# Casting transfers for the upper 16-bit halves, counts over three PSUM banks and new orders in the lead of a two-layer graph kernel

### Which function is being tuned?

```python
def reference(x, adj, W1, b1, W2, b2, Wq, Wk, Wv):
    h = relu(layernorm(x))
    # layer 0: the 16 first neighbours of each node (top_k of the mask), mean, two dense layers
    _, idx = top_k(adj.astype(float32), 16)
    hidden = h + sum(h[idx], axis=1) / 16
    x = x + relu(hidden @ W1 + b1) @ W2 + b2
    # layer 1: attention over the neighbours of the transposed mask
    h = relu(layernorm(x))
    q, k, v = h @ Wq.T, h @ Wk.T, h @ Wv.T
    attn = softmax(where(adj.T, q @ k.T, -1e30))
    return x + where(adj.T, attn, 0) @ v
```

### What does the change do?

- The upper halves of the five weights come by converting transfers that GpSimd issues from the float32 weights in memory; the float32 weights are loaded as before for the lower halves. VectorE's casts go, and its `w_low(0)` and `w_low(1)` move behind `hid_low(0)`.
- The upper halves of the features of the first seven chunks (`CAST`) come by converting transfers from one place in SBUF to another, two under way at most; ScalarE casts only the last.
- Counts of block 0 go over three banks (one matmul more for each tile) and row counts over three buffers.
- TensorE takes three chunk sums between the last counts, and turns pads and reach behind the last chunk and the self sums of block 0.
- VectorE and ScalarE follow new orders in the lead; a square root at the start of ScalarE's list loads its table.

```diff
+COUNTS = 3
+BANKS = 3
+CAST = 7
...
+        counts_ps = ps[:, 1:1 + BANKS, :]
...
+            for n, w in enumerate((W1, W2, Wq, Wk, WvT)):
+                pool.dma_start(w_split[n][0], w.rearrange("(c p) n -> p c n", p=P)).then_inc(w_hi[n], 16)
+
+            for i in range(CAST):
+                pool.wait_ge(ln0_h_done, i + 1)
+                if i >= 2:
+                    pool.wait_ge(h_cast[i % 2], 16 * (i // 2))
+                c = FIRST[i]
+                pool.dma_start(h_hi[:, c * E:(c + 1) * E, :], h_f[i % LN]).then_inc(h_cast[i % 2], 16)
...
-                    dve.wait_ge(tile_counted, (c + 1) * E + 2)
+                    dve.wait_ge(tile_counted, min((c + 1) * E + BANKS, NB * E))
...
             def split_h(i):
-                dve.wait_ge(h_hi_ready, i + 1)
+                if i < CAST:
+                    dve.wait_ge(h_cast[i % 2], 16 * (i // 2 + 1))
+                else:
+                    dve.wait_ge(h_hi_ready, i - CAST + 1)
...
             def w_low(n):
                 dve.wait_ge(w_loaded[n], 16)
-                nc.vector.tensor_copy(w_split[n][0], w_f[n]).then_inc(w_hi, 1)
-                dve.wait_ge(w_hi, n + 1)
+                dve.wait_ge(w_hi[n], 16)
                 nc.vector.tensor_tensor(w_split[n][1], w_f[n], w_split[n][0], ALU.subtract).then_inc(w_lo, 1)
...
             scan(0, 0)
             ln0_a(0)
+            ln0_b(0)
             scan(0, 1)
             scan(0, 2)
-            ln0_b(0)
             ln0_a(2)
             pick(0, 0)
+            split_h(0)
+            ln0_b(2)
             pick(0, 1)
             scan_all(1)
-            ln0_b(2)
             pick(0, 2)
+            ln0_a(4)
+            split_h(1)
             pick(0, 3)
+            scan_all(2)
+            split_h(2)
+            ln0_b(4)
             pick(0, 4)
+            ln0_a(6)
+            split_h(3)
             pick(0, 5)
+            split_h(4)
+            ln0_b(6)
             pick(0, 6)
             pick(0, 7)
             pad_first()
-            split_h(0)
-            split_h(1)
-            ln0_a(4)
-            scan(2, 0)
-            split_h(2)
-            ln0_b(4)
-            scan(2, 1)
-            scan(2, 2)
-            split_h(3)
-            ln0_a(6)
-            scan(3, 0)
-            split_h(4)
-            ln0_b(6)
-            scan(3, 1)
-            scan(3, 2)
             split_h(5)
-            w_low(0)
-            w_low(1)
+            scan_all(3)
             split_h(6)
+            split_h(7)
             pad_rows(1)
-            split_h(7)
...
             hid_low(0)
+            w_low(0)
+            w_low(1)
             pick(1, 2)
...
             act.wait_ge(dve_consts, 1)
+            nc.scalar.activation(std[:, LN, 0:1], eps_col[:], ACT.Sqrt)
...
             ln0_std(0)
+            ln0_h(0)
             near_first(3)
+            ln0_std(2)
             near_first(4)
-            ln0_std(2)
+            ln0_h(1)
             near_first(5)
+            ln0_h(2)
             near_first(6)
-            near_first(7)
-            ln0_h(0)
-            ln0_h(1)
-            sum_signs(0)
-            ln0_h(2)
             ln0_h(3)
             ln0_std(4)
-            sum_signs(1)
             ln0_h(4)
+            near_first(7)
+            sum_signs(0)
             ln0_h(5)
             ln0_std(6)
+            ln0_h(6)
+            sum_signs(1)
+            ln0_h(7)
             sum_signs(2)
-            ln0_h(6)
             sum_signs(3)
-            ln0_h(7)
...
-                if t >= 1:
-                    nc.tensor.matmul(bank, every, picked8[:, 0, t - 1, :], start=(t == 1), stop=False,
-                                     skip_group_check=True)
+                for back in range(BANKS - 1, 0, -1):
+                    if t >= back:
+                        nc.tensor.matmul(bank, every, picked8[:, 0, t - back, :], start=(t < BANKS and back == t),
+                                         stop=False, skip_group_check=True)
...
-            for c in range(NB):
+            for c in range(5):
                 count_chunk(c)
+            for n in range(3):
+                sum_picks(0, FIRST[n])
+                count_chunk(n + 5)
             count_total()
-            for n in range(NB - 1):
+            for n in range(3, NB - 1):
                 sum_picks(0, FIRST[n])
+            sum_picks(0, FIRST[NB - 1])
             pe.wait_ge(consts_ready, 5)
+            add_self(0)
             turn_pads(1)
             turn_reach(1)
-            sum_picks(0, FIRST[NB - 1])
-            add_self(0)
```

More of the change, by code:

```diff
@@ L128, in two_layers @@
         count = [carve([PAIRS + 2], BF16, 2) for _ in range(2)]
-        past = [c[:, 2:PAIRS + 2] for c in count]
-        shifted_pairs = [bass.AP(c.tensor, c[:, 1:2].offset, [list(c.ap[0]), [1, PICK // 2], [1, 2]]) for c in count]
         w1 = [carve([DC, HID], F16, 2) for _ in range(2)]
@@ L188, in two_layers @@
         near32 = near.bitcast(U32)
+        carve([2], BF16, 2)
+        count_at = q_in[:, 1].rearrange("p s c i -> p (s c i)").bitcast(BF16)
+        count.append(bass.AP(count_at.tensor, count_at.offset, [list(count_at.ap[0]), [1, PAIRS + 2]]))
+        past = [c[:, 2:PAIRS + 2] for c in count]
+        shifted_pairs = [bass.AP(c.tensor, c[:, 1:2].offset, [list(c.ap[0]), [1, PICK // 2], [1, 2]]) for c in count]
         at[0] = 0
@@ L221, in two_layers @@
         adj_in_loaded, q_loaded, x1_loaded, out_stored = sem("adj_in_loaded"), sem("q_loaded"), sem("x1_loaded"), sem("out_stored")
-        consts_ready, w_hi, w_lo = sem("consts_ready"), sem("w_hi"), sem("w_lo")
+        consts_ready, w_lo = sem("consts_ready"), sem("w_lo")
+        w_hi = [sem(f"w_hi{n}") for n in range(5)]
         pool_order, dve_order = sem("pool_order"), sem("dve_order")
@@ L230, in two_layers @@
             "tile_counted", "count_read", "total_ready", "near_ready", "picks_ready"))
+        h_cast = [sem(f"h_cast{u}") for u in range(2)]
         masks_ready, reach_ready = sem("masks_ready"), sem("reach_ready")
@@ L409, in scan @@
                     return
-                buf, before = past[k % 2], -float(PICK)
+                buf, before = past[k % COUNTS], -float(PICK)
                 byte = rows[:, k % ROWS, :].rearrange("p (w t) -> p w t", t=2)
@@ L414, in scan @@
                     dve.wait_ge(rows_loaded[k % ROWS], 16 * (k // ROWS + 1))
-                    if k >= 2:
-                        dve.wait_ge(summed, k - 1)
+                    if k >= COUNTS:
+                        dve.wait_ge(summed, k - COUNTS + 1)
                     order.mark(nc.vector.tensor_tensor_scan(buf[:, 0:half], byte[:, 0:half, 0], byte[:, 0:half, 1],
@@ L429, in scan @@
                     total = buf[:, PAIRS - 1:PAIRS].unsqueeze(2).to_broadcast([P, PICK // 2, 2])
-                    order.mark(nc.vector.tensor_tensor(room, shifted_pairs[k % 2], total, ALU.subtract))
+                    order.mark(nc.vector.tensor_tensor(room, shifted_pairs[k % COUNTS], total, ALU.subtract))
                     order.wait()
@@ L455, in pad_first @@
                 order.mark(nc.vector.scalar_tensor_tensor(first_pad[0:PICK], first_counts[0:PICK],
-                                                          reach[0:PICK, 2 * NB + 1:2 * NB + 2], far[0:PICK, 1, :],
+                                                          reach[0:PICK, 2 * NB + 1:2 * NB + 2],
+                                                          counts_ps[0:PICK, (NB * E - 1) % BANKS, :],
                                                           ALU.subtract, ALU.is_ge))
@@ L847, in ln0_h @@
                 last.then_inc(ln0_h_done, 1)
+                f = FIRST[i]
+                if i < CAST:
+                    return
                 act.wait_ge(ln0_h_done, i + 1)
-                f = FIRST[i]
                 nc.scalar.copy(h_hi[:, f * E:(f + 1) * E, :], h_f[i % LN]).then_inc(h_hi_ready, 1)
@@ L859, in near_first @@
                     if t == 0:
-                        nc.scalar.copy(first_counts[0:PICK], far[0:PICK, 0, :])
-                    last = nc.scalar.activation(picked[:, 1, t, :], far[:, t % 2, :], ACT.Relu, scale=-256.0,
+                        nc.scalar.copy(first_counts[0:PICK], counts_ps[0:PICK, 0, :])
+                    last = nc.scalar.activation(picked[:, 1, t, :], counts_ps[:, t % BANKS, :], ACT.Relu, scale=-256.0,
                                                 bias=reach[:, 2 * NB:2 * NB + 1])
@@ L883, in sum_signs @@
                     with nc.allow_low_precision(reason="whole numbers within 2048"):
-                        nc.scalar.activation(past[k % 2], past[k % 2], ACT.Sign,
+                        nc.scalar.activation(past[k % COUNTS], past[k % COUNTS], ACT.Sign,
                                              accum_out=spread[:, k % (2 * E):k % (2 * E) + 1]).then_inc(summed, 1)
@@ L1176, in count_tile @@
             def count_tile(t):
-                bank = far[:, t % 2, :]
+                bank = counts_ps[:, t % BANKS, :]
                 if t % E == 0:
```

(15 more changed lines are left out.)

### What did one profiled run look like?

The page is one execution under the profiler, slowest core; times in us unless marked ns, Lnnn a source line. Parts: engine busy times, 40 slices in busy tenths (PEclk is TensorE's granted clock), DMA queues, the critical chain, the costliest instruction groups (busy, mean ns, idle before and its releaser), DMA issues.

```text
span 1138.7 us, 19695 instructions
## 1 busy us (share of the span) xinstructions
PE 1088.6 (96%) x6933; PEld 669.5 (59%) x6933; DVE 883.0 (78%) x981; ACT 685.2 (60%) x719; POOL 373.4 (33%) x188
## 2 busy tenths in 40 slices
PE   7779789999999989989999999999999999999988
PEld 2235445555555545456666666666666666666677
DVE  6769598888883327888788888888888888889870
ACT  6976577878676443365466466466466466465373
POOL 0011022220231111044345345345344344344474
PEclk9899999999999999999999999999999999999999
DMA  9512324244231121210002002002002002002010
GB/s 329 164 64 103 130 77 165 93 149 166 82 104 38 56 93 47 84 38 19 19 28 84 18 28 83 18 28 83 18 28 83 18 28 83 18 28 64 0 37 19
DMA packets 66649, 80.13 MB, mean 70 GB/s; under 512 B 4016, under 2 KB 50480, under 8 KB 66608
## 3 DMA queue, kind: packets, MB, share of 16 engines
q1 hardware_dynamic: 26816, 50.74, 13.5%
q10 hardware_dynamic: 39792, 28.84, 7.8%
HBM read 66.98 MB, written 12.58 MB: 70 GB/s over the span
## 4 chain that ended last, share of the span: by engine, by line
issue 67%; POOL 22%; PE 5%; ACT 3%; DVE 2%; POOLq 1%; DMA 0%; DVEq 0%; ACTq 0%
POOL region L392 18%; POOL region L380 3%; POOL region L377 2%; PE ps L1412 1%; PE ps L1413 1%; PE ps L1414 1%; ACT region L861 1%; ACT v_lo L845 1%; PE ps L1183 1%; PE ps L1188 0%; DVE region L421 0%; PE ps L1186 0%; DVE region L475 0%; ACT region L850 0%; DMA region<-in_adj_cols 0%
## 5 line engine op out<-in xcount | busy, mean ns | idle before, releaser
L392 POOL TENSOR_TENSOR region<-region 128x1024 f16<-128x1024 f32 x128 | 295.4, 2308 | 400.8 <-ACT region L1143 400.7
L1142 ACT ACTIVATE region<-region 128x1024 f16 (+1 forms) x128 | 135.2, 1056 | 291.5 <-DVE region L752 282.6
L1412 PE MATMUL ps<-v_hi,region 128*128 (+1 forms) x1024 | 280.8, 274 | 4.4 <-ACT region L1155 4.4
L1414 PE MATMUL ps<-v_hi,region 128*128 (+1 forms) x1024 | 280.2, 274 | 0.0
L1413 PE MATMUL ps<-v_lo,region 128*128 (+1 forms) x1024 | 279.7, 273 | 0.0
L1397 PE MATMUL ps<-region,kT_hi 128*128 (+1 forms) x1024 | 263.7, 380 | 7.7 <-DVE region L717 4.1
L1238 PE MATMUL ps<-region 128*128 128x512 fp8e4 x1024 | 230.0, 382 | 12.6 <-DVE region L475 10.2
L717 DVE SCALAR_TENSOR_TENSOR region<-region,ps 128x512 f32 (+2 forms) x256 | 168.7, 681 | 58.4 <-PE ps L1397 54.8
L730 DVE TENSOR_TENSOR region<-region 128x1024 f32<-128x1024 f32 x112 | 178.1, 1590 | 18.7 <-DVE region L717 13.4
L1238 PEld LDWEIGHTS ps<-region 128*128 128x128 f16 x1024 | 99.7, 98 | 131.9 <-DVE region L475 12.9
L1397 PEld LDWEIGHTS ps<-region,kT_hi 128*128 (+1 forms) x1024 | 100.1, 98 | 110.5 <-issue 11.4
(11 more groups left out here) (119 smaller groups left out, 1041.6 us busy)
## 6 DMA issues: line engine op xcount, KB each, us to landing
region<-in_adj_cols SPq DMA_DIRECT2D x64, 256.0 KB, 4.8
region<-in_adj ACTq DMA_DIRECT2D x64, 256.0 KB, 2.7
region<-in_adj SPq DMA_DIRECT2D x28, 512.0 KB, 3.4
x_scratch<-region ACTq DMA_DIRECT2D x8, 512.0 KB, 2.6
q_scratch<-region ACTq DMA_DIRECT2D x8, 512.0 KB, 4.1
region<-q_scratch SPq DMA_DIRECT2D x8, 512.0 KB, 4.2
region<-x_scratch SPq DMA_DIRECT2D x8, 512.0 KB, 3.3
out<-region SPq DMA_DIRECT2D x8, 512.0 KB, 3.0
```

The costliest lines, as they stand in the source:

```text
L392: nc.gpsimd.tensor_tensor(p_lo[:, slot], p_f[:, slot % 2], p_hi[:, slot], ALU.subtract).then_inc(p_ready, 1)
L1142: nc.scalar.activation(p_hi[:, slot], place, ACT.Exp)
L1412: nc.tensor.matmul(acc[:, e, 0:D + 1], hi, v_hi[:, tile, 0:D + 1], start=first, stop=False)
L1414: last = nc.tensor.matmul(acc[:, e, 0:D + 1], lo, v_hi[:, tile, 0:D + 1], start=False, stop=final)
```

### How fast was the old version?

| what | us |
|---|---|
| time before, median of 3 runs (1142.82 to 1143.62) | 1143.32 |
| profiled execution: its time / its span | 1140.53 / 1138.7 |
| TensorE / VectorE / ScalarE / GpSimd busy over the span | 1088.6 / 883.0 / 685.2 / 373.4 |
| TensorE / VectorE / ScalarE busy in 0 to 80 us | 59.60 / 55.63 / 61.33 |
| TensorE busy in 80 to 140 us / in 140 to 560 us | 54.11 / 408.40 |
| VectorE: one statistics step `ln0_a` / its scaling `ln0_b` | 3.4 / 0.4 |
| VectorE: one product `pick` / one subtraction `split_h` | 0.6 / 1.1 |
| VectorE: cast of a 128x1024 weight | 0.6 |
| ScalarE: the features of a chunk / their cast | 2.1 / 0.95 |

### Did it help?

The edit cost 1.3% of the run time.

The changed kernel took 1155.84 us (median of 4 runs, 1154.47 to 1158.41) against 1143.07 us (median of 4, 1141.69 to 1143.62): a ratio over the runs of 1.0127, with a 95% interval of 1.0108 to 1.0146 (the two medians alone give 1.0112). By the medians it is slower by 12.8 us.

A forecast was written before the change was run, and what follows sets the result against it. The prediction took VectorE's order in the lead as the path: last product near 54 us, row near 66, sums near 80, block 1 near 86, 6 us later, carried to the end as 1149.5 us, range 1139 to 1156.

The forecast's parts named there:

- VectorE's waits on the way to block 0's last product: In the lead, waits for the input, ScalarE's square roots and the casting transfers: some 8 us added to VectorE's work.
- A shift of block 1's start goes to the end one for one.: From block 1's first sum, at 79.96 us before, TensorE is nearly full, so any shift carries to the end.
- VectorE's order becomes the path, and block 0's last product ends near 54 us: In the lead, three scans and five subtractions before that product, 41 us after 4.86 us, plus 8 us of waits.
- The load of row tile 3 lands 12 us after that product.: On SyncE's queue behind block 1's columns, the row for scan 3 lands near 66 us.
- Scan, subtraction, two chunk sums and the self sums take 14 us.: After the row lands: scan 3 ends near 71 us, the subtraction and sums near 80 us.
- The turning of block 1's pads, 5.0 us, is no longer covered by sums.: On TensorE, from turning the pads to the end of block 1's first product: 5.0 us, now behind the sums.
- 80 + 5 up to 86: Block 1's start: sums ending near 80 us, then 5.0 us for pads and reach, forecast near 86 us.
- the forecast of 6 us: Block 1 starts near 86 us, 6 us later than before, giving 1149.5 us in all; slower given 0.68.

### Why the prediction had the cause right and the size wrong

The main cause of the 12.8 us: SyncE's queue works in order, and the load of row tile 3 stands in it behind loads that wait for the products of block 0, though its own buffer was free from 22.39 us on. The new orders finish those products at 61.86 us instead of 36.8, so the row landed 11.09 us after VectorE was ready to scan it; two subtractions, and TensorE's last two chunk sums, stood behind that scan. With that one load moved ahead of those waits, and nothing else, the time fell from 1155.84 to 1143.63 us, not told apart from the kernel before run beside it (1140.86 us; ratio 1.0015, 0.9997 to 1.0032).

The step of the prediction that failed is the size of one term: it put VectorE's waits on the way to block 0's last product at 8 us, from a walk through the new orders and from no row. They were 16 us, and the clock that TensorE lost was not in the sum.

Point by point:

- *A shift of block 1's start goes to the end one for one.* It held in the profiled executions: the start moved from 79.96 to 97.73 us, by 17.8, and the span grew by 17.9. The medians of the runs differ by less, 12.8 us; where single executions lose or win some us was not followed.
- *VectorE's order becomes the path, and block 0's last product ends near 54 us.* The mechanism was right; this term was the worst sized. It ended at 61.86 us, 7.9 us later than forecast. VectorE's work was sized about right; its waits from its first scan to that product were some 16 us, not 8: 6.04 for the features (3.22 before), 7.7 for ScalarE's square roots, 2.2 for the casting transfers. The three chunk sums moved between the counts may be part of it: ScalarE stood 7.26 us up to 37.95 us for a count that TensorE made behind the first of them; what that cost the square roots was not tried.
- *The load of row tile 3 lands 12 us after that product.* It was 13.9 us (75.76 - 61.86): 4.4 us of issues in order, and 9.52 us of transfer. 1.9 us short.
- *Scan, subtraction, two chunk sums and the self sums take 14 us.* They took 16.9, mainly because the forecast left out the clock. TensorE came out of a wait of 13.70 us, and its next 32 matmuls took 9.74 us; with the row's load moved ahead they took 7.08. The step came out 2.9 us short.
- *The turning of block 1's pads, 5.0 us, is no longer covered by sums.* From turning them to the end of the next product took 5.06 us, as read before (5.0). TensorE waited 3.04 us in it and ran its next 32 matmuls in 8.74 us. With the turning put back ahead of the last chunk, beside the row's load, the time fell by a further 4.7 us to 1138.96: the mechanism and its size were right.

So block 1 was forecast for 86 us and came at 97.73: 7.9 + 1.9 + 2.9 us, less the 1 us by which the forecast had rounded 80 + 5 up to 86. All three errors lie on one side: the forecast of 6 us took the quiet case of each.

What the casting transfers take off ScalarE and VectorE did not show in the time. With the casting transfers undone in the changed kernel it took 1158.41 us (ratio 1.0143, 1.0096 to 1.0191), no better and no worse that can be told. With them alone in the kernel before it took 1146.79 us against 1140.86: there the transfer replaced a cast that the next step was waiting for. The counts over three banks were not tried by themselves; with the row's load and the turning of the pads in better places the rest of the change, all together, gave a ratio of 0.9982 (0.9966 to 0.9997).

### What carries over to other kernels?

When an order of work is changed on one engine, look at what the queues that issue loads wait for: a load whose own buffer is long free can be held back by an unrelated wait ahead of it in the same queue. Size a path with the waits that the new order makes, not with the busy times alone, and add what TensorE loses after a long wait. A casting transfer frees an engine but here took 3.1 to 5.3 us (medians) for a cast of 0.95 us: in the kernel before, where the result was needed next, the whole took 5.9 us longer with these transfers, and in the changed kernel, where it was not, no gain could be told.

### What did the runs show of the hardware?

Casting transfers of 128x1024 float32 to float16 within SBUF landed 3.1 us after issue in the changed kernel and 5.3 us (both medians) in the kernel before with casting alone; ScalarE's cast took 0.95 us. The Trainium skill, in DMA: Bandwidth & Descriptors, section Anatomy of one DMA — SWDGE (gpsimd) path, fits a transfer issued by GpSimd as about 2.0 us plus its bytes over 436 GB/s. By our estimate that is 2.6 us for the 256 KB written and 3.2 us for the 512 KB read; the 3.1 us lie between them, and the 5.3 us do not.

The five converting weight loads, beside the float32 loads that feed the features, moved VectorE's first statistics from 10.37 to 13.15 us (11.90 us with casting alone in the kernel before); with the casting undone they began at 9.84 us, and the wait for the features was 2.4 us instead of 6.04. The casting of the features cannot be the reason, since its first transfer was issued only at 22.04 us.

A short wait could cost TensorE its clock too: after 2.92 us of waiting the first 16 matmuls of block 0's sums took 6.35 us in the changed kernel (granted clock 0.56), where others of 16 took 3.63. It did not always: in the kernel before, 16 matmuls after a wait of 3.09 us took 3.63 us (granted clock 1.00).
